# Chunked cross-attention on one core: 640 DMA issues of three kinds move from ScalarE's instruction stream to SyncE's

## The chip, the cores and the metric

The kernel runs on one core of a Trainium2 chip. The metric is the device time of one execution in microseconds, as a median of several runs. Two kernels are compared on the same chip.

## The reference, cut to what matters

```python
# x, ctx: (32, 256, 2048) f32; mask: (32, 1, 2048), all ones here
# W_in (768, 256), b_in, W_out (256, 256), b_out; 8 heads of 32, chunks of 64 tokens
def _chunk_attn(q, k, v, masks, W_in, b_in, W_out, b_out):      # q = k = v = ctx
    qh, kh, vh = proj(q, Wq, bq), proj(k, Wk, bk), proj(v, Wv, bv)   # t.transpose(0, 2, 1) @ W.T + b
    scores = jnp.einsum('bnqhd,bnkhd->bnhqk', qh, kh) * scale
    scores = scores + jnp.where(km[:, :, None, None, :] > 0, 0.0, NEG)
    attn = jax.nn.softmax(scores, axis=-1)
    out = jnp.einsum('bnhqk,bnkhd->bnqhd', attn, vh).reshape(N, T, C)
    out = out @ W_out.T + b_out
    return out.transpose(0, 2, 1) * masks
out = _chunk_attn(ctx, ctx, ctx, mask, W_in, b_in, W_out, b_out) + x
mu  = jnp.mean(out, axis=2, keepdims=True)
var = jnp.mean(jnp.square(out - mu), axis=2, keepdims=True)
return (out - mu) * jax.lax.rsqrt(var + EPS)
```

## The kernel before, in words

The 32 batches of 2048 tokens are cut into 4 blocks of 512 tokens each (128 blocks, `n`), and a block into 2 units of 256 tokens (256 units, `u` from 0 to 7 within a batch). Every engine runs a program of its own. All of them call `steps(B)` for a batch, which goes over the 8 units; the order within a step is written out by hand, in a software pipeline: in one step TensorE scores the next unit, multiplies the probabilities of the unit before the last with the values, and makes the projections of blocks one or two ahead. `h` is 0 in the first and 1 in the second step of a block. All waits are on semaphores that the producer raises.

What TensorE does in a step: `scores(u + 1)`; with h = 0 the output projection (`project_out`, L307), with h = 1 the keys (`project_k`, L253); then `probs_times_v(u - 2)` (L354); then with h = 0 the values (`project_v`, L285), with h = 1 the queries (`project_q`, L253). A query projection writes the PSUM bank that the key projection used, so it waits until ScalarE has copied the keys out (`k_f_done`, L260).

ScalarE copies projections out of PSUM (`k_f` L459, `q_f` L450, `v_f` L467), rounds the context to `ctx_hi` (L420), takes the exponentials (L428), copies the attention result (`o_hi` L437, `o_f` L444) and normalises finished blocks of a batch (`normalise`, L479). In the kernel before it also issues three kinds of DMA at the head of its steps: the mask of a block (`load_mask`, L388, from DRAM), the swap of the values between the partition halves (`move_values`, two DMAs SBUF to SBUF, L409) and the store of a finished block (`store`, two DMAs, L398). Stores fall in the steps u = 6, 7, 0 and 1; masks and values in every step with h = 1.

SyncE issues all other DMAs: the context blocks (`load_ctx`, L193, h = 1), the blocks of x (`load_x`, L201, h = 0), and in every step `move_probs(u)`: eight DMAs SBUF to SBUF (L216) that rearrange the transposed probabilities of unit u from `squares` into `prob_t`. `move_probs(u)` waits for VectorE's transpose of the unit (`turned`, L209) and for the product that last read the same buffer (`pv_done` of unit u - 2, L210, profile line L168). `probs_times_v(u)` waits for all eight (`moved`, L347). `squares` and `prob_t` have two buffers, `x_raw` two, `ctx_raw` and `mask_all` four, `v_x` three.

GpSimd turns the mask into `neg_rows` (`masked_keys`, L558; in the step after the one whose head loads that mask), which `scores` of the first unit of the block waits for (L316). It also subtracts `ctx_lo` (L535) and `o_lo` (L567), divides the probabilities (L528) and adds x (L545). VectorE takes maxima and sums, transposes the probabilities (L626) and evacuates the output projection (L646).

SyncE and ScalarE each have a DMA queue of their own (q1 and q10 in the profile).

Of the kernel before, what the change touches and what calls it, by code (L numbers as in the profile page):

```python
# [12 lines left out]
P = 128  # L13
BATCHES, C, T = 32, 256, 2048
HEADS, DH, CHUNK = 8, 32, 64
HALVES = C // P
ROWS = P // DH
BLOCK = 512
BLOCKS = T // BLOCK
TPB = BLOCK // P  # L20
UNIT = 256
UPB = BLOCK // UNIT
# [3 lines left out]
V_RING = 3  # L26
# [15 lines left out]
def attention_kernel(nc, x, ctx_in, mask, w_in_t, b_in, w_out_t, b_out, out):  # L42
    stack = ExitStack()
    with stack:
        def sb(name, shape, dt):
            return stack.enter_context(nc.sbuf_tensor(name, shape, dt))
# [4 lines left out]
        def sem(name):  # L51
            return stack.enter_context(nc.semaphore(name))
# [3 lines left out]
        mask_all = sb("mask_all", [P, BLOCKS, BLOCK], F32)  # L56
        y = sb("y", [P, 2, HALVES, BLOCKS, BLOCK], F32)
# [15 lines left out]
        v_f = sb("v_f", [P, V_RING, UPB, TPU, C], F32)  # L73
        v_x = sb("v_x", [P, V_RING, UPB, TPU, P], F32)
# [30 lines left out]
        mask_loaded = [sem(f"mask_loaded{j}") for j in range(BLOCKS)]  # L105
        x_loaded = [sem(f"x_loaded{j}") for j in range(2)]
        out_stored = [[[sem(f"out_stored{i}{j}{f}") for f in range(HALVES)] for j in range(BLOCKS)] for i in range(2)]
# [13 lines left out]
        v_f_done = sem("v_f_done")  # L121
        v_moved = [sem(f"v_moved{i}") for i in range(V_RING)]
# [11 lines left out]
        pv_done = sem("pv_done")  # L134
# [4 lines left out]
        y_done = sem("y_done")  # L139
# [5 lines left out]
        z_done = sem("z_done")  # L145
# [5 lines left out]
        def count(B, per, n):  # L151
            return B * per + n

        def there(B, n, per):
            return 0 <= per * B + n < per * BATCHES

        def unit_there(B, u):
            return there(B, u, UNITS)

        def block_there(B, n):  # L160
            return there(B, n, BLOCKS)
# [4 lines left out]
        def wait(eng, semaphore, value):  # L166
            if value > 0:
                eng.wait_ge(semaphore, value)  # L168
# [8 lines left out]
        def batches(steps):  # L177
            for B in range(-1, BATCHES + 2):
                steps(B)

        @block.sync
        def _(sp):
            sp.dma_start(w_raw, w_in_t.rearrange("(h p) n -> p h n", p=P)).then_inc(w_loaded, 16)
            sp.dma_start(wo_raw, w_out_t.rearrange("(h p) n -> p h n", p=P)).then_inc(w_loaded, 16)
            sp.dma_start(b_cols[:, :], b_in).then_inc(w_loaded, 16)
            sp.dma_start(bo_cols[:, :], b_out).then_inc(w_loaded, 16)


            def load_ctx(n):
                if not block_there(0, n):  # L190
                    return
                wait(sp, ctx_lo_done, 2 * (n - BLOCKS + 1))
                sp.dma_start(ctx_raw[:, n % BLOCKS, :, :],  # L193
                             ctx_in[bass.ds(n // BLOCKS, 1), :, n % BLOCKS * BLOCK:(n % BLOCKS + 1) * BLOCK].rearrange(
                                 "b (f p) t -> p (b f) t", p=P)).then_inc(ctx_loaded[n % BLOCKS], 16)

            def load_x(n):
                if not block_there(0, n):
                    return
                wait(sp, added, 2 * (n - 1))  # L200
                sp.dma_start(x_raw[:, n % 2, :, :],  # L201
                             x[bass.ds(n // BLOCKS, 1), :, n % BLOCKS * BLOCK:(n % BLOCKS + 1) * BLOCK].rearrange(
                                 "b (f p) t -> p (b f) t", p=P)).then_inc(x_loaded[n % 2], 16)

            def move_probs(B, u):

                if not unit_there(B, u):
                    return
                sp.wait_ge(turned, count(B, UNITS, u + 1))  # L209
                wait(sp, pv_done, count(B, UNITS, u - 1))  # L210
                for f in range(HALVES):
                    for a in range(2):
                        for b in range(2):
                            source = slice(f * CHUNK + a * SQ, f * CHUNK + (a + 1) * SQ)
                            target = slice(f * CHUNK + b * SQ, f * CHUNK + (b + 1) * SQ)
                            sp.dma_start(prob_t[target, u % 2, a, :, :],  # L216
                                         squares[source, u % 2, b, :, :]).then_inc(moved[u], 16)

            for n in range(BLOCKS):
                load_ctx(n)  # L220
            for n in range(2):
                load_x(n)

            def steps(B):
                for u in range(UNITS):
                    j, h = BLOCKS * B + u // UPB, u % UPB
                    if h == 1:
                        if j >= -2:
                            load_ctx(j + 6)
                    elif j >= 3:  # L230
                        load_x(j - 1)
                    move_probs(B, u)

            batches(steps)
            for i in range(2):
                for j in range(BLOCKS):
                    for f in range(HALVES):
                        sp.wait_ge(out_stored[i][j][f], 16 * BATCHES // 2)
# [140 lines left out]

        @block.scalar  # L380
        def _(act):

            def load_mask(n):
                if not block_there(0, n):
                    return

                wait(act, y_done, 2 * (n - BLOCKS + 1))
                act.dma_start(mask_all[:, n % BLOCKS, :],  # L388
                             mask[bass.ds(n // BLOCKS, 1), :, n % BLOCKS * BLOCK:(n % BLOCKS + 1) * BLOCK].rearrange(
                                 "b a t -> (b a) t").broadcast_to([P, BLOCK])).then_inc(mask_loaded[n % BLOCKS], 16)  # L390

            def store(n):
                if not block_there(0, n):
                    return
                batch, j = n // BLOCKS, n % BLOCKS
                for f in range(HALVES):
                    act.wait_ge(z_done, 2 * n + f + 1)
                    act.dma_start(out[bass.ds(batch, 1), f * P:(f + 1) * P, j * BLOCK:(j + 1) * BLOCK].rearrange(  # L398
                        "b p t -> (b p) t"), y[:, batch % 2, f, j, :]).then_inc(out_stored[batch % 2][j][f], 16)

            def move_values(n):

                if not block_there(0, n):
                    return
                act.wait_ge(v_f_done, 2 * (n + 1))
                wait(act, pv_done, UPB * (n - V_RING + 1))
                for f in range(HALVES):
                    there, here = slice((1 - f) * CHUNK, (2 - f) * CHUNK), slice(f * CHUNK, (f + 1) * CHUNK)
                    act.dma_start(v_x[here, n % V_RING, :, :, :].rearrange("p h t n -> p (h t) n"),  # L409
                                 v_f[there, n % V_RING, :, :, f * P:(f + 1) * P].rearrange(  # L410
                                     "p h t n -> p (h t) n")).then_inc(v_moved[n % V_RING], 16)

            def split_ctx(B, n, part):
                if not block_there(B, n):
                    return
# [66 lines left out]
            def steps(B):  # L482
                for u in range(UNITS):
                    j, h = u // UPB, u % UPB

                    n = BLOCKS * B + j
                    if h == 1:
                        if n >= 2:
                            load_mask(n + 2)
                        move_values(n + 1)  # L490
                    store(BLOCKS * (B - 1) + u - 6 if u >= 6 else BLOCKS * (B - 2) + u + 2 if u < 2 else -1)
                    done = BLOCKS * (B - 1) + u - 5 if u >= 5 else BLOCKS * (B - 2) + 3 if u == 0 else -1
                    normalise(done, 0)

                    if h == 0:
                        split_ctx(B, j + 2, 1)
                    else:
                        split_ctx(B, j + 3, 0)
                        keys(B, j + 2, 0)
                    exponentials(B, u + 1)  # L500
                    if h == 1:
                        keys(B, j + 2, 1)
                    high_attention(B, u - 2)
                    if h == 0:
                        copy_attention(B, u - 2)
                    normalise(done, 1)
                    for f in range(HALVES):
                        if h == 0:
                            values(B, j + 1, f)
                        else:  # L510
                            queries(B, j + 2, f)

            for n in range(BLOCKS):
                load_mask(n)
            batches(steps)

        @block.gpsimd
# [199 lines left out]
```

## Time and profile before

| | before |
|---|---|
| median of 3 runs | 2101.43 us (2098.26 to 2102.29) |
| profiled execution: its own time, its span | 2101.43 us, 2099.5 us |
| TensorE matmul busy | 2009.1 us, 96% of the span |
| VectorE, GpSimd, ScalarE busy | 80%, 74%, 60% |
| DMA: q1 (SyncE), q10 (ScalarE), share of 16 engines | 47.2%, 22.9% |
| mean granted TensorE clock | 0.988 |

The profiled execution is the run that gave the median. Issuing a DMA isn't counted as busy time of ScalarE; it shows up as idle time ahead of the instruction behind it, put down to "issue". For SyncE no busy time is given at all: its rows are the issues (SPq) and the waits between them.

### The profile page before, as it was taken

To read this page: it belongs to the slowest core of one execution; us is meant where nothing else is said; L and a number is where in the kernel's file an instruction comes from. 1 tells how busy PE (TensorE), PEld (TensorE's weight loads), DVE (VectorE), ACT (ScalarE), POOL (GpSimd) and SP (SyncE) were. 2 spreads that over 40 slices of the span, in tenths; PEclk is the share of its full clock that TensorE was granted. 3 is DMA by queue.
4 is the path that set the end of the run, shared out by engine and by line. 5 is a ranking of instruction groups with operands and counts; after the bars stand their busy time and mean duration, and the time that the engine had idled before them with its cause. 6 is when DMAs were issued, how large, how long until landed. Compare 5 with 4: busy or idle time off the path is not lost.

```text
span 2099.5 us, 96354 instructions
## 1 busy us (share of the span) xinstructions
PE 2009.1 (96%) x42504; PEld 1629.1 (78%) x42504; DVE 1688.0 (80%) x2053; ACT 1257.9 (60%) x1921; POOL 1562.3 (74%) x1062
## 2 busy tenths in 40 slices
PE   6999999999999999999999999999999999999994
PEld 5887877787778787777777778778777787778883
DVE  4788878888888888888888888888788888788884
ACT  3556666656666665666655666566566556665653
POOL 4687777777777777777777777777677787777773
PEclk9999999999999999999999999999999999999996
DMA  5567777767777777776777777777777777677764
GB/s 158 139 181 204 205 206 206 202 185 201 205 206 197 202 200 199 211 208 192 198 199 196 210 209 198 196 199 202 194 197 201 195 195 210 197 195 194 196 174 150
DMA packets 294111, 410.05 MB, mean 195 GB/s; under 512 B 47424, under 2 KB 113216, under 8 KB 293696
## 3 DMA queue, kind: packets, MB, share of 16 engines
q1 hardware_dynamic: 168768, 269.64, 47.2%
q10 hardware_dynamic: 124928, 134.26, 22.9%
q8 instruction: 336, 5.51, 1.2%
q14 instruction: 79, 0.65, 0.1%
HBM read 168.82 MB, written 67.11 MB: 112 GB/s over the span
## 4 chain that ended last, share of the span: by engine, by line
PE 83%; ACTq 7%; ACT 5%; issue 3%; POOL 1%; DVE 1%; DMA 0%; SPq 0%; POOLq 0%; DVEq 0%
PE proj_bank L253 29%; PE proj_bank L285 19%; PE proj_bank L307 18%; PE o_bank L354 8%; PE score_bank L330 7%; ACTq L409 4%; ACTq L398 3%; PE score_bank L323 2%; ACT k_f L459 2%; ACT v_f L467 1%; ACT ctx_hi L420 1%; DMA ctx_raw<-ctx 0%; ACT y L479 0%; POOL y L545 0%; POOL ctx_lo L535 0%
## 5 line engine op out<-in xcount | busy, mean ns | idle before, releaser
L528 POOL TENSOR_TENSOR prob<-prob,recip 128x1024 f32<-128x1024 f32 x256 | 487.2, 1903 | 307.4 <-DVE recip L618 305.8
L603 DVE TENSOR_REDUCE row_max<-score_bank 128x16 f32<-128x1024 f32 x256 | 313.3, 1224 | 306.2 <-PE score_bank L330 302.9
L535 POOL TENSOR_TENSOR ctx_lo<-ctx_raw,ctx_hi 128x512 fp32r<-128x512 f32 x256 | 331.6, 1295 | 134.6 <-ACT ctx_hi L420 133.1
L428 ACT ACTIVATE prob<-prob 128x1024 f32<-128x1024 f32 x256 | 270.2, 1056 | 227.4 <-DVE prob L607 226.6
L253 PE MATMUL proj_bank<-ctx_hi,w_hi 128*128 128x512 f32 x1024 | 353.9, 427 | 43.4 <-ACT k_f L459 38.6
L614 DVE TENSOR_REDUCE sums<-prob 128x16 f32<-128x1024 f32 x256 | 305.6, 1194 | 28.9 <-ACT prob L428 28.5
L545 POOL TENSOR_TENSOR y<-y,x_raw 128x512 f32<-128x512 f32 x256 | 325.1, 1292 | 4.8 <-DVE y L646 4.8
L607 DVE TENSOR_TENSOR prob<-score_bank,row_max 128x1024 f32<-128x1024 f32 x256 | 313.4, 1224 | 8.8
L253 PE MATMUL proj_bank<-ctx_hi,w_lo 128*128 128x512 f32 x1024 | 319.8, 393 | 0.0
L479 ACT ACTIVATE y<-y,shift,rstd 128x512 f32<-128x512 f32 x256 | 208.2, 815 | 185.7 <-issue 165.7
L253 PE MATMUL proj_bank<-ctx_lo,w_hi 128*128 128x512 f32 x1024 | 318.4, 392 | 0.0
L626 DVE STREAM_TRANSPOSE squares<-prob 128x1024 f32<-128x1024 f32 x256 | 315.8, 1234 | 2.1 <-POOL prob L528 2.1
L420 ACT ACTIVATE ctx_hi<-ctx_raw 128x512 fp32r<-128x512 f32 x256 | 159.0, 621 | 160.8 <-issue 148.6
L354 PEld LDWEIGHTS o_bank<-prob_t,v_f 64*32 64x32 f32 x8192 | 180.6, 105 | 92.9 <-issue 92.6
L253 PEld LDWEIGHTS proj_bank<-ctx_hi,w_hi 128*128 128x128 f32 x1024 | 168.1, 189 | 103.9 <-ACT k_f L459 67.8
L558 POOL TENSOR_SCALAR neg_rows<-mask_all 128x512 bf16<-128x512 f32 x128 | 246.3, 1924 | 0.0
L467 ACT ACTIVATE v_f<-proj_bank 128x512 f32<-128x512 f32 x256 | 152.8, 597 | 141.4 <-PE proj_bank L285 141.4
L330 PE MATMUL score_bank<-k_f,q_f 32*64 32x64 f32 x16384 | 233.4, 228 | 1.9 <-issue 1.9
L354 PE MATMUL o_bank<-prob_t,v_f 64*32 64x64 f32 x8192 | 223.2, 224 | 7.1 <-issue 4.0
L253 PEld LDWEIGHTS proj_bank<-ctx_hi,w_lo 128*128 128x128 f32 x1024 | 193.2, 189 | 44.1
L253 PEld LDWEIGHTS proj_bank<-ctx_lo,w_hi 128*128 128x128 f32 x1024 | 193.1, 189 | 43.7
L330 PEld LDWEIGHTS score_bank<-k_f,q_f 32*64 32x64 f32 x16384 | 224.5, 131 | 2.4 <-issue 2.4
(43 smaller groups left out, 3666.0 us busy)
## 6 DMA issues: line engine op xcount, KB each, us to landing
prob_t<-squares SPq DMA_DIRECT2D x2048, 64.0 KB
ctx_raw<-ctx SPq DMA_DIRECT2D x128, 512.0 KB
x_raw<-x SPq DMA_DIRECT2D x128, 512.0 KB
out<-y ACTq DMA_DIRECT2D x256, 256.0 KB, 4.7
mask_all<-mask ACTq DMA_DIRECT2D x128, 256.0 KB, 3.9
v_x<-v_f ACTq DMA_DIRECT2D x256, 128.0 KB
y<-w_in_t SPq DMA_DIRECT2D x1, 768.0 KB, 6.7
y<-w_out_t SPq DMA_DIRECT2D x1, 256.0 KB, 7.2
```

The source lines that it names most:

```text
L253: last = pe.matmul(proj_bank[:, f, :], w[:, h, col + f * P:col + (f + 1) * P], c[:, n % 2, h, :], start=(a == 0 and h == 0), stop=(a == 2 ...
L285: last = pe.matmul(proj_bank[:, f, t * C:(t + 1) * C], c[:, n % 2, h, tok:tok + P], w[:, h, 2 * C:3 * C], start=(a == 0 and h == 0), stop= ...
L307: last = pe.matmul(proj_bank[:, f, :], w[:, h, f * P:(f + 1) * P], o[:, m % 2, :, h, :], start=(a == 0 and h == 0), stop=(a == 2 and h == 1))
L330: last = pe.matmul(score_bank[f * CHUNK:(f + 1) * CHUNK, r, c * CHUNK:(c + 1) * CHUNK], q_f[head, j % 2, f, tokens], k_f[head, j % 2, f, t ...
L354: last = pe.matmul(o_bank[r * DH:(r + 1) * DH, f, c * CHUNK:(c + 1) * CHUNK], values, prob_t[keys, u % 2, :, r * CPU + c, :], start=True, ...
L528: pool.tensor_tensor(part, part, slots(recip[:, u % 2, :]), ALU.mult).then_inc(norm_done, 1)
L535: pool.tensor_tensor(ctx_lo[:, n % 2, :, tokens], ctx_raw[:, n % BLOCKS, :, tokens], ctx_hi[:, n % 2, :, tokens].bitcast(F32), ALU.subtrac ...
L545: pool.tensor_tensor(part, part, x_raw[:, m % 2, f, :], ALU.add).then_inc(added, 1)
L603: dve.tensor_reduce(row_max[:, :].rearrange("p (r c) -> p r c", c=CPU), rows, AX_X, ALU.max).then_inc(max_done, 1)
L607: dve.tensor_tensor(prob[:, u % 2, :, :, :], rows, slots(row_max[:, :]), ALU.subtract).then_inc(less_done, 1)
L614: dve.tensor_reduce(sums[:, :], prob[:, u % 2, :, :, :].rearrange("p r c k -> p (r c) k"), AX_X, ALU.add).then_inc(sums_done, 1)
L626: dve.transpose(squares[:, u % 2, :, :, :], prob[:, u % 2, :, :, :].rearrange("p r c (b j) -> p b (r c) j", j=SQ)).then_inc(turned, 1)
```

## The change

`load_mask`, `store` and `move_values` are taken out of ScalarE's program and put into SyncE's, with the same waits and the same semaphores. In SyncE's step with h = 1 the mask and the values go ahead of `load_ctx`; the store goes ahead of `move_probs` in the steps that have one. The first four masks are issued between the first loads of context and x. The DMAs themselves (sizes, shapes, number: 128 masks, 256 value moves, 256 stores) stay as they are, as does all arithmetic.

```diff
--- before.py
+++ after.py
@@ in the program of SyncE @@
+            def load_mask(n):
...
+                wait(sp, y_done, 2 * (n - BLOCKS + 1))
+                sp.dma_start(mask_all[:, n % BLOCKS, :],
...
+            def store(n):
...
+                for f in range(HALVES):
+                    sp.wait_ge(z_done, 2 * n + f + 1)
+                    sp.dma_start(out[bass.ds(batch, 1), f * P:(f + 1) * P, j * BLOCK:(j + 1) * BLOCK].rearrange(
+                        "b p t -> (b p) t"), y[:, batch % 2, f, j, :]).then_inc(out_stored[batch % 2][j][f], 16)
+
+            def move_values(n):
...
+                sp.wait_ge(v_f_done, 2 * (n + 1))
+                wait(sp, pv_done, UPB * (n - V_RING + 1))
+                for f in range(HALVES):
+                    there, here = slice((1 - f) * CHUNK, (2 - f) * CHUNK), slice(f * CHUNK, (f + 1) * CHUNK)
+                    sp.dma_start(v_x[here, n % V_RING, :, :, :].rearrange("p h t n -> p (h t) n"),
...
             for n in range(BLOCKS):
                 load_ctx(n)
+                if n < 2:
+                    load_mask(n)
             for n in range(2):
                 load_x(n)
+                load_mask(n + 2)
 
             def steps(B):
                 for u in range(UNITS):
                     j, h = BLOCKS * B + u // UPB, u % UPB
                     if h == 1:
+                        if j >= 2:
+                            load_mask(j + 2)
+                        move_values(j + 1)
                         if j >= -2:
                             load_ctx(j + 6)
                     elif j >= 3:
                         load_x(j - 1)
+
+                    store(BLOCKS * (B - 1) + u - 6 if u >= 6 else BLOCKS * (B - 2) + u + 2 if u < 2 else -1)
                     move_probs(B, u)
@@ in the program of ScalarE @@
-            def load_mask(n):
...
-            def store(n):
...
-            def move_values(n):
...
             def steps(B):
                 for u in range(UNITS):
                     j, h = u // UPB, u % UPB
 
-                    n = BLOCKS * B + j
-                    if h == 1:
-                        if n >= 2:
-                            load_mask(n + 2)
-                        move_values(n + 1)
-                    store(BLOCKS * (B - 1) + u - 6 if u >= 6 else BLOCKS * (B - 2) + u + 2 if u < 2 else -1)
                     done = BLOCKS * (B - 1) + u - 5 if u >= 5 else BLOCKS * (B - 2) + 3 if u == 0 else -1
                     normalise(done, 0)
...
-            for n in range(BLOCKS):
-                load_mask(n)
             batches(steps)
```

## Rows read from the trace of the kernel before

**Rows 1.** Page: shares of the chain that ended last, by engine.

```profile
PE 83%; ACTq 7%; ACT 5%; issue 3%; POOL 1%; DVE 1%; DMA 0%; SPq 0%; POOLq 0%; DVEq 0%
```

**Rows 2.** Waits, all engines: who waited for whom, us in total, times, longest.

```profile
ACT y L479 <- issue: 165.7, 119, 3.7
ACT ctx_hi L420 <- issue: 148.6, 65, 3.9
...
PE proj_bank L253 <- ACT k_f L459: 38.6, 50, 2.0
```

**Rows 3.** Chain in order of time, 950 to 1100 us: start, us, what.

```profile
977.66 0.61 ACT v_f L467
...
978.29 0.63 ACTq L409
...
980.54 0.86 ACTq L398
...
983.29 0.58 ACT k_f L459
...
1010.40 0.24 PE score_bank L323 x8
...
1025.81 0.24 PE score_bank L323 x8
...
1041.28 0.61 ACT v_f L467
```

**Rows 4.** SyncE's own waits, 300 to 1900 us.

```profile
SPq L168 <- PE o_bank L354: 122.9, 107, 4.0
SPq L216 <- DVE squares L626: 116.0, 99, 1.3
SPq L193 <- POOL ctx_lo L535: 11.7, 11, 1.5
```

**Rows 5.** By tile, the DMA issues: duration ns min/median/max, first and last start.

```profile
L216 SPq DMA_DIRECT2D prob_t<-squares x2048: 507/592/2227, 40.9 to 2073.0; - x187
...
L193 SPq DMA_DIRECT2D ctx_raw<-ctx x128: 368/590/1891, 3.0 to 1974.7; - x128
...
L388 ACTq DMA_DIRECT2D mask_all<-mask x128: 334/347/750, 0.7 to 2033.6; - x128
...
L409 ACTq DMA_DIRECT2D v_x<-v_f x256: 597/635/2206, 28.1 to 2050.3; - x128
...
L398 ACTq DMA_DIRECT2D out<-y x256: 338/530/1896, 145.3 to 2096.3; - x128
```

**Rows 6.** Timeline of SyncE, 1008 to 1023 us: start, us, line, count.

```profile
1008.69 6.05 SPq L216 DMA_DIRECT2D prob_t<-squares  x8
1014.78 0.58 SPq L193 DMA_DIRECT2D ctx_raw<-ctx  x1
1015.47 6.94 SPq L216 DMA_DIRECT2D prob_t<-squares  x8
```

**Rows 7.** Timeline of ScalarE, 1006 to 1034 us.

```profile
1010.44 0.60 ACT L467 ACTIVATE v_f<-proj_bank 128x512 f32<-128x512 f32 x1 [0.84 <-PE proj_bank L285]
1010.45 0.35 ACTq L388 DMA_DIRECT2D mask_all<-mask  x1
1011.07 1.28 ACTq L409 DMA_DIRECT2D v_x<-v_f  x2
...
1025.85 0.35 ACTq L388 DMA_DIRECT2D mask_all<-mask  x1
```

**Rows 8.** Page, DMA issues: KB each, median us to landing.

```profile
mask_all<-mask ACTq DMA_DIRECT2D x128, 256.0 KB, 3.9
```

**Rows 9.** Chain in order of time, 1000 to 1034 us: the products with the values.

```profile
1021.95 0.79 PE o_bank L354 x53
...
1029.71 0.81 PE o_bank L354 x53
```

**Rows 10.** Timeline of GpSimd, 1006 to 1045 us: a block's mask.

```profile
1022.18 1.93 POOL L558 TENSOR_SCALAR neg_rows<-mask_all 128x512 bf16<-128x512 f32 x1
```

More of the change, by code:

```diff
@@ L195, in load_ctx @@
                                  "b (f p) t -> p (b f) t", p=P)).then_inc(ctx_loaded[n % BLOCKS], 16)
+            def load_mask(n):
+                if not block_there(0, n):
+                    return
+                wait(sp, y_done, 2 * (n - BLOCKS + 1))
+                sp.dma_start(mask_all[:, n % BLOCKS, :],
+                             mask[bass.ds(n // BLOCKS, 1), :, n % BLOCKS * BLOCK:(n % BLOCKS + 1) * BLOCK].rearrange(
+                                 "b a t -> (b a) t").broadcast_to([P, BLOCK])).then_inc(mask_loaded[n % BLOCKS], 16)
             def load_x(n):
@@ L203, in load_x @@
                                  "b (f p) t -> p (b f) t", p=P)).then_inc(x_loaded[n % 2], 16)
+            def store(n):
+                if not block_there(0, n):
+                    return
+                batch, j = n // BLOCKS, n % BLOCKS
+                for f in range(HALVES):
[3 more added lines that the diff above has]
+            def move_values(n):
+                if not block_there(0, n):
+                    return
+                sp.wait_ge(v_f_done, 2 * (n + 1))
[3 more added lines that the diff above has]
+                    sp.dma_start(v_x[here, n % V_RING, :, :, :].rearrange("p h t n -> p (h t) n"),
+                                 v_f[there, n % V_RING, :, :, f * P:(f + 1) * P].rearrange(
+                                     "p h t n -> p (h t) n")).then_inc(v_moved[n % V_RING], 16)
             def move_probs(B, u):
@@ L381, in _ @@
         def _(act):
-            def load_mask(n):
[L384 to L390, printed above, removed]
-            def store(n):
[L393 to L399, printed above, removed]
-            def move_values(n):
[L403 to L411, printed above, removed]
             def split_ctx(B, n, part):
```

## The prediction, made before the changed kernel was run

> **What bounds the kernel now.** I read the page first for the busy times and the chain, then the waits, then the chain and the timelines of single steps, and last SyncE's own waits, since SyncE has no busy time on the page. 83% of the chain lies on TensorE, so TensorE bounds the kernel, but 7% lies in ScalarE's DMA issues (ACTq) [rows 1]. Those issues also show as ScalarE's idle time put down to "issue", 165.7 + 148.6 = 314 us [rows 2].
>
> How they reach TensorE is to be seen in one step with a store [rows 3]: `v_f` starts at 977.66, behind it come the value moves (L409) and the stores (L398), of which the first piece each is shown, and the `k_f` behind them ends only at 983.87. The query projection waits for that `k_f`. Where nothing disturbs, a block of two steps takes 1025.81 - 1010.40 = 15.41 us [rows 3], so a batch of four blocks would take 61.6 us. The batch measured from the same `v_f` to the next lasts 1041.28 - 977.66 = 63.62 us [rows 3]. So ScalarE's issues cost at most some 2.0 us a batch, over 32 batches 64 us; the wait of TensorE that names them alone is 38.6 us [rows 2].
>
> SyncE is the other side. From 300 to 1900 us it waited 122.9 + 116.0 + 11.7 = 250.6 us [rows 4], 15.7% of the time. All the rest goes into issuing. Per batch of 63.62 us that is 9.96 us free and 53.66 us occupied, for 72 issues (64 of `prob_t`, 4 of context, 4 of x): 0.745 us for each with the gap behind it. The median issue is 0.592 us [rows 5] and the gap about 0.04 us (1008.69 + 6.05 = 1014.74, next at 1014.78, [rows 6]); the other 0.11 us on average is issues that are stretched, up to 2.2 us [rows 5]. The reader is to see here that SyncE has less free time than its role suggests.
>
> **The change part by part.** *Taken from ScalarE:* 20 issues a batch (4 masks, 8 value moves, 8 stores). ScalarE's step with h = 1 then begins with `ctx_hi` right behind `v_f`; `k_f` comes earlier by 1.4 to 3.9 us in the steps where it was late. What this can give is the 2.0 us a batch from above, if nothing else becomes late. At the end of the run ScalarE's last stores stand between its last normalisations; without them the tail is about 1 us shorter (an estimate: three issues in between at their minimum of 0.338 us [rows 5]).
>
> *Added to SyncE:* the same 20 issues. At ScalarE's medians [rows 5] they are 4 x 0.347 + 8 x 0.635 + 8 x 0.530 = 10.71 us, and 20 gaps of 0.04 us make 11.5 us a batch. SyncE's sum is 53.66 + 11.5 = 65.2 us a batch, against 63.62 us now and 61.6 us that TensorE needs. The free 9.96 us don't hold it.
>
> How an issue of these costs on SyncE isn't in the trace of before, so I bound it. Below: the minima of the same rows, 4 x 0.334 + 8 x 0.597 + 8 x 0.338 = 8.82, with gaps 9.6, sum 63.3 us. Lower still if SyncE's stretched issues come from ScalarE issuing at the same time: were every issue of SyncE's at its median, its old 72 would take 72 x 0.632 = 45.5 us, and with the moved ones it would need 57 us, less than TensorE's 61.6. Above: the moved issues get SyncE's own average stretch of 0.11 us each on top of the medians, another 2.3 us, sum 67.4 us. I take 65.2: the medians already hold contention between the two issuers for the moved ones, and SyncE's stretched issues also occur while ScalarE issues nothing: the group at 1015.47 took 6.94 us for eight [rows 6] with none of ScalarE's issues between 1012.35 and 1025.85, while the one at 1008.69, beside which ScalarE issued a mask and two value moves [rows 7], took 6.05. That speaks against a cause that leaves with ScalarE's issues.
>
> *The Trainium skill weighed against this.* The page "DMA: Bandwidth & Descriptors", section "Issuing engines are not separate DMA queues", says that DMAs run on the same 16 engines whoever starts them, and that starting them from several engines only saves the issuing sequencer's time, "which is usually small relative to the DMA itself". By the last clause SyncE would take the issues for nothing and the sum would be TensorE's 61.6 us a batch. The trace disagrees with that clause for this kernel: issuing takes 53.66 of 63.62 us.
>
> *Order and waits on SyncE.* A wait at the head of SyncE's step holds `move_probs(u)` behind it, and through it TensorE's product. The added waits are met: SyncE gets to the step with h = 1 at 1014.78 (today's `load_ctx`, [rows 6]), while the values it must move are ready at 1010.44 + 0.60 = 1011.04 [rows 7], 3.7 us earlier; `y_done` and `z_done` belong to work of the steps before. So the waits cost nothing by themselves; they cost 3.7 us less than a ScalarE that is late. What counts is the time in front of `move_probs`: about 0.39 + 1.35 = 1.7 us in a step with h = 1, and 1.1 us in each step with a store.
>
> *What room there is.* The group of eight issued from 1008.69 ends at 1014.74; with 3.9 us to landing, which the mask needs [rows 8], it has landed at 1018.6, and the product that reads it starts at 1021.95 [rows 9]: 3.3 us to spare. The next: 1015.47 + 6.94 + 3.9 = 1026.3 against 1029.71, 3.4 us. A block without stores adds 1.7 us to SyncE, one with stores 3.9 us, and SyncE has 2.5 us free per block (9.96 / 4). TensorE, no longer held by `k_f`, takes 0.5 us of that away. So SyncE falls back 1.9 us in each of the two store blocks and catches up 0.3 in each of the others, some 3.2 us a batch. That eats the 3.3 us in about one batch; from then on TensorE waits for `prob_t`, and the kernel runs at SyncE's 65.2 us a batch.
>
> The mask is the second place. It was issued at 1010.45 [rows 7], on SyncE it is at 1014.78; with 3.9 us it lands at 1018.7, and GpSimd takes it at 1022.18 [rows 10]: 3.5 us left where there were 7.8. With SyncE late by about 3.3 us this is just used up, so GpSimd may wait too; it shifts work that then isn't the bound, and I cost it at nothing, at most at the 1 us of a block in which both meet. The first four masks and the first loads cost nothing: the first `ctx_raw` is still issued first.
>
> **Sum.** +65.2 - 63.62 = +1.6 us a batch, 32 batches: +50 us; tail -1 us. The profiled execution's own time is 2101.43 us, which is also the median: 2150 us.
>
> **Rivals.**
>
> *SyncE keeps up, TensorE alone is the bound* (the opposite side). The 314 us of ScalarE's issue idle are gone and `k_f` is never late: -2.0 x 32 - 1 = 2036 us. It decides when the moved issues and SyncE's own together come below 63.6 us a batch, so when they cost less than 9.96 us; the medians say 11.5, the minima 9.6, so the minima, or the medians with some relief of the stretched issues, do it. The page's clause on issue time, above, ends here too. For it: value moves and stores have minima well under their medians, perhaps because SyncE was issuing at that moment. Against it: the groups above. Between, with 62 to 63.3 us, the time is 2050 to 2090 us.
>
> *A tie.* SyncE's cost lies at its minima with its old stretch: 63.3 to 63.7 us, 2090 to 2105 us.
>
> *SyncE is the bound and stretched more.* A queue with fewer gaps could stretch more of its issues: 67.4 us a batch, +3.8 x 32 = 2222 us. A cause for still more is in the transfers: the eight moves then stand in one queue behind 512 KB of stores and the values. The Trainium skill's page "DMA: Bandwidth & Descriptors", section "Queues, rings and completion order", has each DMA engine take turns between the queues it has work for, which the moves lose once they share a queue with the stores; no row here separates that. If the landing alone grew by 2 us it would stay inside the 3.3 us; it counts only together with a late SyncE.
>
> **How the numbers follow.** SyncE the bound at around its medians, 2110 to 2200 us: 0.55, and its time is the predicted one, 2150. SyncE keeping up or nearly, under 2097 us: 0.29. A tie within 0.2%, about what a measurement of this kernel can tell from no change (2097 to 2106 us): 0.05. Stretched more, over 2200 us: 0.11. So slower 0.66, same 0.05, faster 0.29. Cases of both signs hold much of the chance; the range of 2060 to 2208 us leaves out about 0.2, the lowest part of the first rival (0.12) and the top of the last (0.08). The likeliest case's own range is 2110 to 2200.
>
> **What the profile of the changed kernel would show.** If right: SyncE's waits from 300 to 1900 us fall from 250 us to well under 100; TensorE's product (L354) waits for the DMA of `prob_t`, which it never did long; its wait for `k_f` (38.6 us) is gone, and so is ScalarE's idle time at "issue"; the chain has SPq where it had ACTq; a batch takes about 65 us. Value moves on SyncE take about 0.6 us, stores 0.35 to 0.55, masks 0.35. Wrong: SyncE's issues of `prob_t` all near 0.59 us with ScalarE silent (then the sum of the bounds gives the first rival); value moves clearly shorter on SyncE than on ScalarE; or a wait for `v_f` or a store in front of `move_probs`, which would add to the slow side.

## The result: 4.6% slower, and the profile after

| | before | changed |
|---|---|---|
| median | 2101.86 us (2098.26 to 2106.39, 4 runs) | 2197.97 us (2195.79 to 2200.52, 4 runs) |
| ratio to before | 1 | 1.0457, 95% interval 1.0431 to 1.0482 |
| profiled execution: its own time, its span | 2101.43 us, 2099.5 us | 2207.34 us, 2205.5 us |
| DMA: q1 and q10, share of 16 engines | 47.2% and 22.9% | 65.4% and none |

The change costs 96 us, 3.0 us a batch. The profiled execution of the changed kernel took 7 us longer than the slowest of its four timed runs, so what is read from its trace adds up to 106 us and not to 96. The page of the changed kernel, its chain by engine and by line:

```profile
PE 40%; SPq 33%; DMA 7%; POOL 7%; issue 6%; DVE 5%; ACT 1%; POOLq 0%; ACTq 0%; DVEq 0%
SPq L246 26%; PE proj_bank L291 16%; PE proj_bank L345 8%; PE proj_bank L323 7%; PE o_bank L392 5%; PE score_bank L368 4%; DMA prob_t<-squares 4%; DMA mask_all<-mask 3%; POOL prob L527 3%; SPq L220 2%; SPq L231 2%; DVE squares L625 2%; POOL neg_rows L557 1%; PE score_bank L361 1%; POOL y L544 1%
```

Against [rows 1], TensorE's share fell from 83% to 40%, ScalarE's issues are gone, and a third of the time that sets the end lies in SyncE issuing DMAs, 26% in the moves of the probabilities (L246, L216 before). These issues are as they were; they are now what everything waits for.

SyncE's own waits, 300 to 1900 us, the changed kernel:

```profile
SPq L210 <- POOL y L544: 12.9, 25, 1.7
SPq L193 <- POOL ctx_lo L534: 8.3, 18, 1.0
SPq L220 <- ACT y L486: 6.8, 10, 1.6
SPq L246 <- DVE squares L625: 4.0, 8, 1.2
```

They sum to 32.0 us where [rows 4] had 250.6: SyncE is occupied for at least 98% of the window. One batch of its timeline (start, us, line, count):

```profile
1000.04 0.58 SPq L202 DMA_DIRECT2D mask_all<-mask  x1
1000.72 1.33 SPq L231 DMA_DIRECT2D v_x<-v_f  x2
1002.10 0.62 SPq L193 DMA_DIRECT2D ctx_raw<-ctx  x1
1002.81 5.61 SPq L246 DMA_DIRECT2D prob_t<-squares  x8
1008.47 1.30 SPq L210 DMA_DIRECT2D x_raw<-x  x1
...
1015.82 0.58 SPq L202 DMA_DIRECT2D mask_all<-mask  x1
1016.50 1.32 SPq L231 DMA_DIRECT2D v_x<-v_f  x2
1017.87 0.65 SPq L193 DMA_DIRECT2D ctx_raw<-ctx  x1
...
1025.05 1.90 SPq L220 DMA_DIRECT2D out<-y  x2
1027.05 5.39 SPq L246 DMA_DIRECT2D prob_t<-squares  x8
1032.49 0.58 SPq L202 DMA_DIRECT2D mask_all<-mask  x1
1033.17 1.32 SPq L231 DMA_DIRECT2D v_x<-v_f  x2
1034.53 0.61 SPq L193 DMA_DIRECT2D ctx_raw<-ctx  x1
1035.19 1.02 SPq L220 DMA_DIRECT2D out<-y  x2
1036.31 6.29 SPq L246 DMA_DIRECT2D prob_t<-squares  x8
1042.64 0.58 SPq L210 DMA_DIRECT2D x_raw<-x  x1
1043.27 0.97 SPq L220 DMA_DIRECT2D out<-y  x2
1044.34 5.34 SPq L246 DMA_DIRECT2D prob_t<-squares  x8
1049.72 0.58 SPq L202 DMA_DIRECT2D mask_all<-mask  x1
1050.40 1.32 SPq L231 DMA_DIRECT2D v_x<-v_f  x2
1051.77 0.62 SPq L193 DMA_DIRECT2D ctx_raw<-ctx  x1
1052.43 1.02 SPq L220 DMA_DIRECT2D out<-y  x2
1053.55 6.79 SPq L246 DMA_DIRECT2D prob_t<-squares  x8
...
1066.96 0.58 SPq L202 DMA_DIRECT2D mask_all<-mask  x1
```

The reader is to see that each row begins 0.04 to 0.10 us behind the end of the one above (where no rows are left out). This batch takes 1066.96 - 1000.04 = 66.92 us, against 63.62 in [rows 3]. Where [rows 6] had nothing between one group of eight and the next but a single load, there are now 2.7 us of issues (1000.04 to 1002.72) and, with a store, 3.7 us (1032.49 to 1036.21).

SyncE's waits in this same stretch, 1000 to 1067 us, are one row:

```profile
SPq L210 <- POOL y L544: 0.5, 1, 0.5
```

It belongs to the load of x at 1042.64, and the timeline shows that SyncE lost nothing there: the load starts 0.04 us behind the group in front of it (1036.31 + 6.29 = 1042.60) and takes 0.58 us, as others do. The view counts a wait when the semaphore is raised behind the end of the issue in front, even if the next issue has started by then. Of the 61 waits above, 59 are of this kind (30.8 of the 32.0 us): their issue starts less than 0.15 us behind the one in front. So SyncE, in this window, has next to no free time at all.

By tile, the moved issues on SyncE (duration ns min/median/max) and one that stayed:

```profile
L202 SPq DMA_DIRECT2D mask_all<-mask x128: 347/580/1508, 3.2 to 2145.8; - x128
L231 SPq DMA_DIRECT2D v_x<-v_f x256: 609/649/2081, 23.7 to 2162.0; - x128
L220 SPq DMA_DIRECT2D out<-y x256: 332/487/2283, 145.6 to 2201.5; - x128
L246 SPq DMA_DIRECT2D prob_t<-squares x2048: 507/592/2516, 36.4 to 2181.9; - x187
```

The first and last starts give the mean length of a batch. Between the first and the last value move lie 31.75 batches (127 blocks; the 0.7 us from the first to the second move of a block is taken off): (2162.0 - 23.7 - 0.7) / 31.75 = 67.3 us, and with [rows 5] (2050.3 - 28.1 - 0.7) / 31.75 = 63.7 us before. A batch got 3.7 us longer, which makes 116 us in all. The ends got shorter: the first value move starts 4.4 us earlier (23.7 for 28.1), and from the last one to the end of the span there are 43.5 us (2205.5 - 2162.0) where there were 49.2. 116 - 4.4 - 5.7 = 106 us is the difference of the two profiled executions.

Set beside [rows 5]: value moves 649 for 635 ns, stores 487 for 530, but a mask 580 where it was 347 on ScalarE. The moves of the probabilities keep their median of 592 and their stretched cases.

The waits of all engines show what became late:

```profile
POOL neg_rows L557 <- DMA mask_all<-mask: 198.1, 108, 4.2
...
DVE squares L625 <- DMA prob_t<-squares: 105.9, 74, 3.3
...
PE o_bank L392 <- DMA prob_t<-squares: 90.3, 70, 5.6
...
PE proj_bank L291 <- ACT k_f L466: 0.3, 1, 0.3
```

The wait for the keys' copy fell from 38.6 us [rows 2] to 0.3. In its place TensorE waits 90.3 us for the moved probabilities, VectorE 105.9 us for the same moves (it needs `squares` back), and GpSimd 198.1 us for masks. TensorE's granted clock is no rival: its mean fell only from 0.988 to 0.980, and SyncE, which everything waits for, issues without a gap whatever that clock is.

### The profile page after: what moved, and what is told of

It reads as the page before. It is cut to its first block, busy times and chain, and to the rows that moved or that the text cites. A ratio compares the mean times of both kernels' runs of the same rounds, so it can differ in the third digit from the quotient of the medians.

```text
span 2205.5 us, 96354 instructions
## 1 busy us (share of the span) xinstructions
PE 2031.7 (92%) x42504; PEld 1652.8 (75%) x42504; DVE 1697.9 (77%) x2053; ACT 1277.6 (58%) x1921; POOL 1553.7 (70%) x1062
## 3 DMA queue, kind: packets, MB, share of 16 engines
q1 hardware_dynamic: 293696, 403.89, 65.4%
## 4 chain that ended last, share of the span: by engine, by line
PE 40%; SPq 33%; DMA 7%; POOL 7%; issue 6%; DVE 5%; ACT 1%; POOLq 0%; ACTq 0%; DVEq 0%
SPq L246 26%; PE proj_bank L291 16%; PE proj_bank L345 8%; PE proj_bank L323 7%; PE o_bank L392 5%; PE score_bank L368 4%; DMA prob_t<-squares 4%; DMA mask_all<-mask 3%; POOL prob L527 3%; SPq L220 2%; SPq L231 2%; DVE squares L625 2%; POOL neg_rows L557 1%; PE score_bank L361 1%; POOL y L544 1%
## 5 line engine op out<-in xcount | busy, mean ns | idle before, releaser
L527 POOL TENSOR_TENSOR prob<-prob,recip 128x1024 f32<-128x1024 f32 x256 | 487.2, 1903 | 355.4 <-DVE recip L617 348.1
L625 DVE STREAM_TRANSPOSE squares<-prob 128x1024 f32<-128x1024 f32 x256 | 316.9, 1238 | 108.3 <-DMA prob_t<-squares 105.9
L557 POOL TENSOR_SCALAR neg_rows<-mask_all 128x512 bf16<-128x512 f32 x128 | 246.1, 1923 | 198.2 <-DMA mask_all<-mask 198.1
L534 POOL TENSOR_TENSOR ctx_lo<-ctx_raw,ctx_hi 128x512 fp32r<-128x512 f32 x256 | 330.0, 1289 | 38.6 <-ACT ctx_hi L427 38.0
L392 PE MATMUL o_bank<-prob_t,v_f 64*32 64x64 f32 x8192 | 223.8, 224 | 91.6 <-DMA prob_t<-squares 90.3
L466 ACT ACTIVATE k_f<-proj_bank,b_cols 128x512 f32<-128x512 f32 x256 | 174.1, 680 | 174.0 <-PE proj_bank L291 173.9
L368 PE MATMUL score_bank<-k_f,q_f 32*64 32x64 f32 x16384 | 241.2, 228 | 33.9 <-issue 33.4
L457 ACT ACTIVATE q_f<-proj_bank,b_cols 128x512 f32<-128x512 f32 x256 | 176.2, 688 | 160.2 <-PE proj_bank L291 159.6
L323 PE MATMUL proj_bank<-w_hi,ctx_hi 128*128 128x256 f32 x1024 | 219.0, 295 | 0.9 <-DVE y L645 0.9
```

Source lines behind the costliest of these rows:

```text
L323: last = pe.matmul(proj_bank[:, f, t * C:(t + 1) * C], c[:, n % 2, h, tok:tok + P], w[:, h, 2 * C:3 * C], start=(a == 0 and h == 0), stop= ...
L368: last = pe.matmul(score_bank[f * CHUNK:(f + 1) * CHUNK, r, c * CHUNK:(c + 1) * CHUNK], q_f[head, j % 2, f, tokens], k_f[head, j % 2, f, t ...
L392: last = pe.matmul(o_bank[r * DH:(r + 1) * DH, f, c * CHUNK:(c + 1) * CHUNK], values, prob_t[keys, u % 2, :, r * CPU + c, :], start=True, ...
L527: pool.tensor_tensor(part, part, slots(recip[:, u % 2, :]), ALU.mult).then_inc(norm_done, 1)
L534: pool.tensor_tensor(ctx_lo[:, n % 2, :, tokens], ctx_raw[:, n % BLOCKS, :, tokens], ctx_hi[:, n % 2, :, tokens].bitcast(F32), ALU.subtrac ...
L625: dve.transpose(squares[:, u % 2, :, :, :], prob[:, u % 2, :, :, :].rearrange("p r c (b j) -> p b (r c) j", j=SQ)).then_inc(turned, 1)
```

## The experiments

Three theories. **Theory 1**, that of the prediction: SyncE's time for issuing is the bound. **Theory 2**: the masks, now issued later, land too late and stop GpSimd, and that is what costs. **Theory 3**: with one queue the data of stores, masks and values stands in front of the moves of the probabilities. All kernels were timed in three rounds beside the kernel before; ratios are to that kernel.

### Each kind of issue alone

The functions exist for both engines, and a tuple says which kinds SyncE issues (at the changed kernel's places; the other kinds stay at ScalarE's old places):

```diff
+ON_SP = ("mask",)        # or ("store",), ("values",), ("values", "store")
...
                     if h == 1:
+                        if "mask" in ON_SP and j >= 2:
+                            load_mask(j + 2)
+                        if "values" in ON_SP:
+                            move_values(j + 1)
                         if j >= -2:
                             load_ctx(j + 6)
                     elif j >= 3:
                         load_x(j - 1)
+                    if "store" in ON_SP:
+                        store(...)
                     move_probs(B, u)
```

> Only the masks are issued by SyncE; stores and value moves stay on ScalarE. Theory 1 (SyncE's issue time is the bound of the changed kernel): SyncE is occupied 53.7 us a batch, plus 4 issues of about 0.69 us with their gaps makes 56.4 us, under TensorE's 61.6; nothing gets slower, ScalarE's late steps get shorter by 0.4 us of some 1.6, so 2085 to 2100 us. Theory 2 (the mask that lands late stops GpSimd, and that is what costs): a visible loss with SyncE far from full, 2105 to 2140 us, GpSimd waiting for the mask. Theory 3 (one shared queue delays the moves of the probabilities behind other data): about unchanged, 2101.

Measured: 2124.17 us against 2103.40, ratio 1.0080 (1.0054 to 1.0106). The number lies in theory 2's range of 2105 to 2140 us, but neither its reason nor theory 1 fits. The profiled execution is one of the faster ones, at 2112.77 us, so its rows show about half of the loss. ScalarE gained nothing; its waits, 300 to 1900 us, in the kernel before:

```profile
ACT y L479 <- issue: 139.5, 99, 3.7
ACT ctx_hi L420 <- issue: 115.0, 49, 3.9
```

and with the masks on SyncE:

```profile
ACT y L520 <- issue: 136.2, 99, 4.0
ACT ctx_hi L461 <- issue: 116.9, 49, 4.0
```

[rows 7] say why: ScalarE issued the mask at 1010.45 while its `v_f` copy ran from 1010.44 to 1011.04. The mask's issue was hidden there already, so moving it could only cost. Theory 2 isn't the cause of the loss either: GpSimd waited for a mask in only two cases in this window:

```profile
POOL neg_rows L602 <- DMA mask_all<-mask: 1.3, 2, 1.0
```

What grew is TensorE's wait in front of the product with the values, here in the kernel before and with the masks on SyncE (300 to 1900 us):

```profile
PE o_bank L354 <- issue: 0.8, 1, 0.8
```

```profile
PE o_bank L395 <- issue: 7.2, 8, 1.8
```

Its cause isn't named by the profile. That the moves of the probabilities were issued later is likely, but not shown.

> Only the stores are issued by SyncE. Theory 1: SyncE 53.7 + 8 x 0.60 = 58.5 us a batch, below TensorE's 61.6; ScalarE loses the part of its issues that made its steps late, so the full 2 us a batch are won: 2035 to 2055 us. Theory 2: the same, as the masks stay on ScalarE. Theory 3 (shared queue): the 512 KB of stores now stand in front of the moves of the probabilities in half of the steps, TensorE waits for these transfers: 2100 to 2150 us.

Measured: 2067.72 us, ratio 0.9807 (0.9764 to 0.9850): faster by 1.9%, though it is less than theory 1 wanted (2035 to 2055). Theory 3 fails: half a megabyte of stores per block in front of the probabilities, on the same queue, and the kernel gains. TensorE's waits, 300 to 1900 us:

```profile
PE proj_bank L294 <- ACT k_f L500: 3.8, 7, 1.0
...
PE o_bank L395 <- DMA prob_t<-squares: 0.5, 1, 0.5
```

SyncE waited 112.9 us of 1600 here (68.3 + 37.6 + 5.4 + 1.6), so it is 93% occupied.

> Only the value moves are issued by SyncE. Theory 1: SyncE 53.7 + 8 x 0.71 = 59.4 us a batch, below TensorE's 61.6; ScalarE keeps mask and stores, its late steps lose 1.4 us or more: 2040 to 2070 us. Theory 2: the same. Theory 3: 2101 or slower.

Measured: 2077.97 us, ratio 0.9849 (0.9799 to 0.9899). Faster by 1.5%, but outside the 2040 to 2070 us of theory 1, and with SyncE at its edge: it waited 22.0 us of 1600. With a batch of 62.6 us in this trace that is 61.7 us occupied, where 59.4 were expected: the medians priced these issues too low.

> The change without its masks: value moves and stores on SyncE, masks on ScalarE. Theory 1: SyncE 53.7 + 5.7 + 4.8 = 64.2 us a batch plus some waits, so 2110 to 2130 us, 2.7 us a batch less than the changed kernel's 66.9. Theory 2 (late masks): the loss of the changed kernel is gone altogether, 2040 to 2080 us, with SyncE not the bound. Theory 3: nearly as slow as the changed kernel, 2160 to 2200, as the masks are the smallest part of the data.

Measured: 2140.94 us, ratio 1.0152 (1.0116 to 1.0187). Each of the two kinds alone makes the kernel faster, both together make it slower: their effects don't add, as they wouldn't if a resource is filled up. SyncE's waits are 26.2 us of 1600. Theory 1 gave 2110 to 2130; it is 11 us beyond that, again on the side of too low a price. The masks then cost 57 us more by medians across runs (2197.97 to 2140.94), 1.8 us a batch.

### Issues without data, and masks without lateness

Spare loads of 8 KB that nobody reads (each into one of eight slots, after a wait for the slot's last load, long met):

```diff
+            def spare_issues(count_of):
+                for _ in range(count_of):
+                    i = len(issued)
+                    issued.append(i)
+                    wait(sp, spare_loaded[i % 8], 16 * (i // 8))
+                    sp.dma_start(spare[:, i % 8, :], mask[bass.ds(0, 1), :, 0:16].rearrange(
+                        "b a t -> (b a) t").broadcast_to([P, 16])).then_inc(spare_loaded[i % 8], 16)
...
                     if h == 1:
+                        if block_there(0, j + 2):
+                            spare_issues(3)
...
+                    if u in (6, 7, 0, 1) and 0 < B <= BATCHES:
+                        spare_issues(2)
                     move_probs(B, u)
```

> The kernel before, with 20 spare loads of 8 KB a batch on SyncE at the places where the changed kernel puts its 20 issues; all real DMAs stay where they were. Theory 1: SyncE's occupied time is 53.7 + 20 x (0.4 to 0.65) = 61.7 to 66.7 us a batch; as slow as the changed kernel (2190 to 2200 us) if a spare load costs 0.65 with its gap, and SyncE's waits gone. Theory 3 (the shared queue's data in front of the probabilities): these loads carry next to no data, so the time stays at 2103 us.

Measured: 2210.72 us against 2102.82, ratio 1.0518 (1.0475 to 1.0562). Twenty issues a batch that carry 5 MB in all in place of the changed kernel's 134 MB make the kernel before as slow as the changed one. Every real DMA of ScalarE is still on its own queue. SyncE's waits, 300 to 1900 us, in this kernel:

```profile
SPq L227 <- DVE squares L643: 13.6, 15, 1.3
SPq L171 <- PE o_bank L371: 6.8, 8, 2.0
SPq L196 <- POOL ctx_lo L552: 3.6, 5, 1.1
```

24.0 us of 1600, and its chain has "SPq 37%". This is theory 1 by itself, 11 us above its 2190 to 2200. (TensorE still waits 35.6 us for the keys' copy here, as ScalarE keeps its issues.) The spare loads also add transfers to SyncE's queue, so the time alone doesn't tell a limit of the queue from the time for issuing. The trace speaks for the latter: the median issue of a probability move stays at 592 ns in every kernel of this study.

> Value moves and stores on SyncE, masks on ScalarE, and at the place where the changed kernel issues its four masks a batch SyncE issues four spare loads of 8 KB that nobody reads. Theory 1 (issue time on SyncE is the bound): it gives back what the masks cost, 4 x 0.4 to 0.7 us a batch on top of 2141 us, so 2190 to 2210 us if a spare load costs what a mask cost on SyncE (0.69 us with its gap), 2185 if it costs 0.35. Theory 2 (the masks' lateness stops GpSimd and is what the masks add): no change, 2141 us, since the masks are on time here.

```diff
+ON_SP = ("values", "store")
...
                     if h == 1:
+                        if j >= 2 and block_there(0, j + 2):
+                            spare_issues(1)
```


Measured: 2216.52 us, ratio 1.0524 (1.0499 to 1.0549). Four issues a batch without data and without a reader cost 76 us on top of 2140.94, at least as much as the four masks did, and 7 us above theory 1's range. They took as long to issue as a mask on SyncE (median 581 ns):

```profile
L244 SPq DMA_DIRECT2D spare<-mask x124: 339/581/1702, 74.6 to 2147.0; - x124
```

> The changed kernel with eight mask buffers in place of four, so that each mask is issued two blocks earlier; the number and place of SyncE's issues are unchanged. Theory 1: SyncE's sum is unchanged and so is the time, 2190 to 2200 us, though GpSimd no longer waits for masks. Theory 2: GpSimd's 198 us of waiting for masks and what hangs on it go, 2140 to 2160 us.

```diff
-        mask_all = sb("mask_all", [P, BLOCKS, BLOCK], F32)
+        mask_all = sb("mask_all", [P, MASKS, BLOCK], F32)     # MASKS = 8, also for mask_loaded and all indices
...
-                wait(sp, y_done, 2 * (n - BLOCKS + 1))
+                wait(sp, y_done, 2 * (n - MASKS + 1))
...
                         if j >= 2:
-                            load_mask(j + 2)
+                            load_mask(j + 4)
```

Measured: 2194.30 us, ratio 1.0425 (1.0405 to 1.0445). GpSimd's waits no longer hold a row for masks, and the interval overlaps that of the changed kernel (1.0431 to 1.0482). GpSimd waits for something else instead:

```profile
POOL prob L530 <- DVE recip L621: 423.3, 226, 7.0
```

In the changed kernel this row had 348.1 us.

Theory 2 is refuted as the cause: 198 us of a wait vanished and bought some 4 us, which the intervals don't tell from nothing.

> The kernel before with 8 spare loads of 8 KB a batch on SyncE, two in each step with h = 1. Theory 1 (only SyncE's full capacity bounds): 53.7 + 8 x 0.69 = 59.2 us a batch, less than the 63.6 that a batch takes, so no change, 2103 us within 0.3%. If each added issue on SyncE costs something even while SyncE has free time (masks alone made the kernel 0.8% slower with four issues a batch), it is 1 to 2% slower, 2120 to 2145 us.

```diff
                     if h == 1:
+                        if block_there(0, j + 2):
+                            spare_issues(2)
                         if j >= -2:
```


Measured: 2122.72 us against 2107.37, ratio 1.0066 (1.0045 to 1.0088). SyncE still had 133.7 us of waits in 1600 (79.8 + 46.5 + 7.4), and yet eight issues a batch cost 15 us, 0.06 us for each. The number is in the second range, 2120 to 2145, though at 0.7% it is less than the 1 to 2% named with it. So SyncE's room isn't free down to the last microsecond. The masks alone showed the same (0.8%), and here too TensorE's wait in front of the product has grown, from 0.8 us:

```profile
PE o_bank L369 <- issue: 7.2, 9, 1.3
```

That the free time isn't evenly spread over the eight steps would explain it, but no run isolates it: it stays open.

### The other repair: the same engines, other places

The kernel before loses its time, 2 us a batch by the prediction's estimate, where ScalarE's issues stand in front of the keys' copy.

> All DMAs stay on the engines of the kernel before, but ScalarE issues the value moves and the stores behind its other work of the step instead of at its head. If the loss of the kernel before was that these issues stood in front of the keys' copy, and SyncE has room as long as nothing is added to it (53.7 of 61.6 us), TensorE's step is never late: 2035 to 2060 us, the fastest of all. If instead the issuing itself disturbs, or the values' copies and the queries behind them become late in place of the keys, it stays at 2090 to 2110 us.

```diff
                     if h == 1:
                         if n >= 2:
                             load_mask(n + 2)
-                        move_values(n + 1)
-                    store(...)
...
                     normalise(done, 1)
+                    if h == 1:
+                        move_values(n + 1)
+                    store(...)
                     for f in range(HALVES):
```

Measured: 2076.16 us, ratio 0.9864 (0.9828 to 0.9900). Faster, but short of the target: the output projection now waits for a query copy.

```profile
PE proj_bank L307 <- ACT q_f L450: 7.1, 18, 0.7
```

> Stores on SyncE as in the run with the stores alone (2068 us), masks and values on ScalarE, but the value moves stand between the two copies of the queries, so nothing stands in front of the keys. Theory 1: SyncE 58.5 us a batch, ScalarE never late: 2040 to 2065 us. If SyncE's room is already short at 58.5 us against 61.6: 2065 to 2080, with TensorE waiting for the probabilities here and there.

```diff
+ON_SP = ("store",)
...
                         if n >= 2:
                             load_mask(n + 2)
-                        move_values(n + 1)
...
                             queries(B, j + 2, f)
+                            if f == 0:
+                                move_values(n + 1)
```

Measured: 2073.32 us, ratio 0.9839 (0.9816 to 0.9862). It landed in the second band, but with no row of TensorE waiting for the probabilities, so the reason given for that band isn't shown.

> All DMAs stay where they are in the kernel before, but ScalarE issues the value moves between the two copies of the queries, and the stores ahead of the exponentials in steps with h = 0, where it waited about 2.3 us. SyncE's sum stays at 53.7 us a batch and TensorE's query copies aren't delayed by stores: 2040 to 2065 us, below the 2076 of the kernel that issues both at the end of the step. If the rest above 61.6 us a batch comes from the issuing itself and not from its place, it stays at 2070 to 2080.

```diff
                     if h == 1:
                         if n >= 2:
                             load_mask(n + 2)
-                        move_values(n + 1)
-                    store(...)
...
                         split_ctx(B, j + 3, 0)
                         keys(B, j + 2, 0)
+                    if h == 0:
+                        if u == 6:
+                            store(BLOCKS * (B - 1))
+                        elif u == 0:
+                            store(BLOCKS * (B - 2) + 1)
+                            store(BLOCKS * (B - 2) + 2)
+                        elif u == 2:
+                            store(BLOCKS * (B - 2) + 3)
                     exponentials(B, u + 1)
...
                             queries(B, j + 2, f)
+                            if f == 0:
+                                move_values(n + 1)
```

Measured: 2058.75 us, ratio 0.9764 (0.9735 to 0.9794): the fastest kernel of the study, 2.4% under the kernel before. All that TensorE still waited for, 300 to 1900 us:

```profile
PE score_bank L330 <- issue: 4.2, 3, 2.6
PE o_bank L354 <- issue: 0.5, 1, 0.5
PE proj_bank L253 <- issue: 0.4, 1, 0.4
PE proj_bank L285 <- issue: 0.3, 1, 0.3
```

Not one row names ScalarE or a DMA. No issue changed its engine. The value moves give the length of a batch again, (2012.7 - 34.8 - 0.7) / 31.75 = 62.3 us:

```profile
L409 ACTq DMA_DIRECT2D v_x<-v_f x256: 597/635/1744, 34.8 to 2012.7; - x128
```

So with TensorE's waits gone the gain is 1.4 us a batch and not 2.0: the 61.6 us that the prediction took from a single block are 0.7 us too few for a batch.

| SyncE issues, a batch | SyncE waits in 1600 us | ratio to before |
|---|---|---|
| 72 (before) | 250.6 | 1 |
| 72, ScalarE's own in idle places | 199.2 | 0.976 |
| 72, ScalarE's own behind its other work | 196.8 | 0.986 |
| 76 (+4 masks) | 223.4 | 1.008 |
| 80 (+8 stores) | 112.9 | 0.981 |
| 80 (+8 stores, ScalarE's value moves later) | 89.0 | 0.984 |
| 80 (+8 value moves) | 22.0 | 0.985 |
| 80 (+8 spare, ScalarE's unchanged) | 133.7 | 1.007 |
| 88 (+values, stores) | 26.2 | 1.015 |
| 92 (+values, stores, 4 spare) | 10.7 | 1.052 |
| 92 (changed kernel, eight mask buffers) | 18.9 | 1.043 |
| 92 (changed kernel) | 32.0 | 1.046 |
| 92 (+20 spare, ScalarE's unchanged) | 24.0 | 1.052 |

Part of each figure in the middle column are releases that fall into an issue already running, as above; below about 32 us it no longer ranks the kernels.

## Why the prediction came out as it did

*The bound and the direction* were right: slower, because SyncE takes 20 more issues a batch than it has time for, with the chain on SPq, the wait for `k_f` gone, and ScalarE's idle time at "issue" gone (no row for it among the waits). Forecast 2150 us, range 2060 to 2208; measured 2197.97, near the upper end and inside the likeliest case's own range of 2110 to 2200. Masks took 0.58 us on SyncE, not the 0.35 that the prediction named as a sign of being right.

*The size was short by 48 us, half of the change.* The term that was sized wrong is the price of the 20 moved issues: 11.5 us a batch, from ScalarE's medians. In the batch shown above, each row counted up to the start of the next, the four masks take 2.72 us, the value moves 5.48 and the stores 5.31, together 13.5 us. With gaps of 0.04 us the prediction had 1.55, 5.40 and 4.56. So 1.2 of the missing 2.0 us are the masks (0.58 us on SyncE for 0.347 on ScalarE, and gaps of 0.10 us), 0.75 the stores, of which some are stretched (two took 1.90 us together) and which also have gaps of 0.10 us, and the value moves were priced right. This holds beyond the one batch: over 300 to 1900 us the mean issue is 0.616 us for a mask, 0.661 for a value move and 0.579 for a store. SyncE's old 72 issues take the other 53.4 us, against the 53.66 of the prediction. The sum is the 66.9 us of this batch, where the prediction had 65.2; the mean batch takes 67.3.

"The waits cost nothing by themselves" held: SyncE has no free time left in which a wait could cost anything. The mask as "the second place" was right as a place (198.1 us of waiting), and right in being cheap: eight buffers removed the wait and bought about 4 us at most.

*The ends.* The prediction had them at -1 us; they gave back 10. One piece has a reason in the pages of the profiles: with the first masks no longer issued by ScalarE at the start, the weights (`y<-w_in_t`) land 4.5 us after their issue, where it was 6.7. It is 4.4 or 4.5 in the three kernels with the masks on SyncE and 6.5 to 6.9 in the others. The shorter end isn't explained.

*Luck.* The batch came out at the length that the prediction's upper bound gave, 67.4 us, and not at the 65.2 that it was worked out with. That the time is still inside the range is in part owed to the ends: with the predicted -1 us there, the profiled execution would have come to some 2216 us.

*Stretched issues.* The prediction argued from two groups that they don't leave with ScalarE's issues. They didn't: eight moves take 5.3 to 6.8 us in the rows above, with no issue of ScalarE's in the whole kernel, against 6.05 and 6.94 in [rows 6]. What stretches them isn't shown by any run.

*The rivals.* "SyncE keeps up" has its point of decision right in kind: with 80 issues in place of 92 it happened (ratio 0.981 and 0.985). "SyncE stretched more" had a batch of 67.4 us, and the batch measured 67.3; its time of 2222 us wasn't reached because of the ends. Its reason, a stretch of 0.11 us on each moved issue, is only part of it: over their medians the means lie 0.04 us higher for masks, 0.01 for value moves and 0.09 for stores, and the rest is the mask's higher median and the gaps. Its second cause, moves that land late behind stores on a shared queue, isn't needed: the stores alone made the kernel faster, and 20 issues without data made it as slow.

*The Trainium skill.* The clause of "DMA: Bandwidth & Descriptors", section "Issuing engines are not separate DMA queues", that the issuing sequencer's time is "usually small relative to the DMA itself", gave 61.6 us a batch, 2036 us. The runs decide against it for this kernel: an issue on a full SyncE costs its whole time (124 loads of 8 KB cost 76 us, 0.61 us each, at a median issue of 0.581 us). Its other half agrees with the runs: with the stores alone on SyncE's queue a store lands after a median of 5.0 us, against 4.7 on ScalarE's.

*What I hadn't seen in the rows.* That the mask's issue on ScalarE was hidden behind the `v_f` copy stood in [rows 7] and I listed it among what ScalarE is rid of. And the total gain at hand, 1.4 us a batch, needed no move between engines: it was a matter of place on ScalarE.

## What to carry to other kernels

Give a DMA-issuing engine a budget like any other: window minus its own waits is its occupied time, and an issue that moves to it costs its full time there, 0.67 us each in this kernel with the gap behind it (13.5 us for 20). Medians are too low a price, as some issues are stretched; and the price on another engine can be another one. Before moving an issue, ask whether it is hidden where it stands (behind a copy still running, or in front of a wait): moving it within its engine's program to such a place gave 2.4%, moving all of them to the other engine cost 4.6%. Check a wait against the timeline before you count it: where the next issue has started by the time of the release, nothing was lost.

## What the runs showed of the hardware that wasn't expected

- The same mask load takes 347 ns to issue on ScalarE and 580 ns on SyncE (medians of 128; why isn't shown); a store takes 530 and 487, a value move 635 and 649 (medians of 256). A load of 8 KB at the mask's place takes 581 ns to issue, as much as one of 256 KB; 640 of them at all 20 places of a batch have a median of 466 ns.
- 640 such small loads made the kernel before 5.2% slower with 5 MB of data.
- Issues on SyncE cost about 0.06 us each even while it waits 8% of the time (eight spare loads a batch: 1.0066), and the four masks alone about 0.13 us each (1.0080).
- In the ten kernels that load the first masks on ScalarE's queue at the start, the weights on SyncE's queue land 6.5 to 6.9 us after their issue; in the three that don't, after 4.4 or 4.5.
